# Routing of a two-layer transformer: slots named by a product and gathered per expert, outputs scattered to token rows, the shared down product behind the experts

### What is the reference?

```python
x = x + attention_a(layernorm(x))      # 1024 tokens, H=256, 16 heads of 16, causal, rope
x = x + ffn(layernorm(x))
x = x + attention_b(layernorm(x))
x = x + ffn(layernorm(x))              # the same weights of ffn both times

def ffn(x):                            # E=16 experts, K=2, I=176, CAPACITY=128, IS=352
    scores = softmax(x @ gate_w.T)
    topk_w, topk_idx = top_k(scores, K)
    flat_idx = topk_idx.reshape(-1)
    order = argsort(flat_idx); sorted_e = flat_idx[order]; sorted_t = order // K
    counts = bincount(flat_idx, length=E); starts = cumsum(counts) - counts
    pos = arange(T * K) - starts[sorted_e]
    buf = zeros((E, CAPACITY, H)).at[sorted_e, pos].set(x[sorted_t], mode='drop')
    expert_out = einsum('eci,eih->ech', silu(buf @ w_gate) * (buf @ w_up), w_down)
    gathered = expert_out[sorted_e, pos]         # pos beyond the end reads slot 127
    out_flat = zeros((T * K, H)).at[order].set(gathered)
    y = (out_flat.reshape(T, K, H) * topk_w[..., None]).sum(axis=1)
    return y + (silu(x @ ws_gate) * (x @ ws_up)) @ ws_down
```

### Which lines change?

For each choice and token tile VectorE makes a 128 by 128 matrix that is one where a column's number is the token's rank, and sixteen accumulated matmuls of it with a table of row and tile numbers give, for every slot of every expert, the number of its token. With it GpSimd gathers one expert's slots directly from the normalised rows, which the sync queue has stored to DRAM, and, when an expert's output is ready, scatters it to rows of the table `y_dram`, ordered by choice and token. Eight gathers are issued ahead; after them a scatter and a gather alternate. The sync queue then loads each tile's two rows per token with a plain DMA. Choices beyond an expert's capacity are added by a small matmul of their weights with row 127 of every expert. The shared down product with this matmul stands behind the experts, and its additions to x go to the end of the layer and the start of the next. The output buffers are eight instead of four. The diff, cut to its core:

```diff
+EO_BUFS = 8
+TAKE_AHEAD = 8
+DOWN_BANKS = [0, 1, 2, 3, 6, 7, 0, 1]
+DOWN_FIRST = 4
...
+        PICK = TOPK * NT
+        picks = parts_all[:, 3 * S:3 * S + PICK * P // 2].bitcast(BF16).rearrange("p (n s) -> p n s", n=PICK)
...
-        slots_dram = nc.dram_tensor("slots_dram", (E * CAP, H), F32, kind="Internal").ap()
-        eo_dram = nc.dram_tensor("eo_dram", (E * CAP, H), F32, kind="Internal").ap()
+        xn_dram = nc.dram_tensor("xn_dram", (S, H), F32, kind="Internal").ap()
+        y_dram = nc.dram_tensor("y_dram", (TOPK * S, H), F32, kind="Internal").ap()
...
-                sp.wait_ge(scattered, (l + 1) * TOPK * NT * 16)
-                for n in range(4):
-                    sp.dma_start(slots[:, 4 * n:4 * n + 4, :],
-                                 slots_dram[n * 4 * P:(n + 1) * 4 * P, :].rearrange("(e p) d -> p e d", p=P)
-                                 ).then_inc(slots_loaded[n], 16)
+                for t in range(NT):
+                    sp.wait_ge(xn_ready, (2 * l + 1) * NT + t + 1)
+                    sp.dma_start(xn_dram[t * P:(t + 1) * P, :], xn[:, t, :]).then_inc(xn_stored, 16)
                 for e in range(E):
                     sp.wait_ge(eo_ready, l * E + e + 1)
-                    sp.dma_start(eo_dram[e * CAP:(e + 1) * CAP, :], eo[e % 4]).then_inc(eo_stored[e % 4], 16)
+                    sp.dma_start(eo_last[e:e + 1, :], eo[e % EO_BUFS][CAP - 1:CAP, :]).then_inc(last_loaded[e % EO_BUFS], 16)
+                for n in range(EO_BUFS):
+                    sp.wait_ge(eo_stored[n], 16 * (l + 1) * E // EO_BUFS)
+                for t in range(NT):
+                    sp.dma_start(gathered[:, :, t, :],
+                                 y_dram[:, :].rearrange("(k t p) d -> t p k d", k=TOPK, t=NT)[t]).then_inc(got[t], 16)
...
-            def gather(l, t):
-                for k in range(TOPK):
-                    nc.gpsimd.indirect_dma_start(
-                        out=gathered[:, k, t, :], out_offset=None, in_=eo_dram,
-                        in_offset=bass.IndirectOffsetOnAxis(ap=get_at[:, k, t:t + 1], axis=0)
-                    ).then_inc(got[t], 16)
+            def take(l, e):
+                nc.gpsimd.indirect_dma_start(
+                    out=slots[:, e, :], out_offset=None, in_=xn_dram,
+                    in_offset=bass.IndirectOffsetOnAxis(ap=take_at[:, e:e + 1], axis=0)
+                ).then_inc(slot_loaded[e], 16)
+            def give(l, e):
+                pool.wait_ge(eo_ready, l * E + e + 1)
+                nc.gpsimd.indirect_dma_start(
+                    out=y_dram, out_offset=bass.IndirectOffsetOnAxis(ap=give_at[:, e:e + 1], axis=0),
+                    in_=eo[e % EO_BUFS], in_offset=None, bounds_check=TOPK * S - 1, oob_is_err=False
+                ).then_inc(eo_stored[e % EO_BUFS], 16)
...
-                    if l > 0 and t + GATHERED < NT:
-                        gather(l - 1, t + GATHERED)
...
+                pool.wait_ge(xn_stored, 16 * NT * (l + 1))
                 pool.wait_ge(slots_known, l + 1)
+                for e in range(TAKE_AHEAD):
+                    take(l, e)
                 if l == 0:
-                    pool.wait_ge(slots_zeroed, 16 * 8)
-                else:
-                    for n in range(4):
-                        pool.wait_ge(slots_loaded[n], 16 * l)
-                for t in range(NT):
-                    for k in range(TOPK):
-                        nc.gpsimd.indirect_dma_start(
-                            out=slots_dram, out_offset=bass.IndirectOffsetOnAxis(ap=put_at[:, k, t:t + 1], axis=0),
-                            in_=xn[:, t, :], in_offset=None, bounds_check=E * CAP - 1, oob_is_err=False
-                        ).then_inc(scattered, 16)
-                for n in range(4):
-                    pool.wait_ge(eo_stored[n], 16 * (l + 1) * E // 4)
-            for t in range(NT):
-                gather(LAYERS - 1, t)
+                    pool.wait_ge(y_zeroed, 16 * 8)
+                pool.wait_ge(give_known, l + 1)
+                for e in range(E):
+                    give(l, e)
+                    if e + TAKE_AHEAD < E:
+                        take(l, e + TAKE_AHEAD)
...
-                        if i >= 4:
-                            act.wait_ge(eo_stored[i % 4], 16 * (i // 4))
-                        nc.scalar.copy(eo[(e - 3) % 4], bank(6 + i % 2)[:, 0:H]).then_inc(eo_ready, 1)
+                        if i >= EO_BUFS:
+                            act.wait_ge(eo_stored[i % EO_BUFS], 16 * (i // EO_BUFS))
+                            act.wait_ge(last_loaded[i % EO_BUFS], 16 * (i // EO_BUFS))
+                        nc.scalar.copy(eo[(e - 3) % EO_BUFS], bank(6 + i % 2)[:, 0:H]).then_inc(eo_ready, 1)
...
+            def add_shared(l, t):
+                i = l * NT + t
+                dve.wait_ge(shared_down, i + 1)
+                nc.vector.tensor_tensor(x_sb[:, t, :], x_sb[:, t, :], bank(DOWN_BANKS[t])[:, 0:H],
+                                        ALU.add).then_inc(shared_added, 1)
             def combine(l, t):
-                dve.wait_ge(got[t], 16 * TOPK * (l + 1))
+                dve.wait_ge(shared_added, l * NT + t + 1)
+                dve.wait_ge(got[t], 16 * (l + 1))
                 for k in range(TOPK):
                     last = nc.vector.scalar_tensor_tensor(out=x_sb[:, t, :], in0=gathered[:, k, t, :],
-                                                          scalar=topw[:, k, t:t + 1], in1=x_sb[:, t, :],
+                                                          scalar=w_in[:, k, t:t + 1], in1=x_sb[:, t, :],
                                                           op0=ALU.mult, op1=ALU.add)
...
+                nc.vector.tensor_scalar(named[:, :, :, 0:E], hot[:, :, :, :], row[:, 0:1], None, ALU.mult)
+                nc.vector.tensor_tensor(named[:, :, :, E:], hot[:, :, :, :],
+                                        tile_no[:, :, :, :].to_broadcast([P, TOPK, NT, E]), ALU.mult).then_inc(named_ready, 1)
...
-                nc.vector.tensor_scalar(slot0[:, :, :], key[:, :, :], -float(CAP), float(E * CAP), ALU.mult, ALU.add)
-                nc.vector.tensor_scalar(slot1[:, :, :], rank[:, :, :], float(CAP), float(4 * E * CAP), ALU.is_ge, ALU.mult)
-                settle(nc.vector.tensor_scalar(slot2[:, :, :], rank[:, :, :], float(CAP - 1), None, ALU.min))
-                nc.vector.tensor_tensor(get_at[:, :, :], slot0[:, :, :], slot2[:, :, :], ALU.add)
-                settle(nc.vector.tensor_tensor(slot1[:, :, :], slot1[:, :, :], rank[:, :, :], ALU.add))
-                nc.vector.tensor_tensor(put_at[:, :, :], slot0[:, :, :], slot1[:, :, :], ALU.add).then_inc(slots_known, 1)
+                for n in range(PICK):
+                    k, t = divmod(n, NT)
+                    nc.vector.tensor_scalar(picks[:, n, :], col[:, :], rank[:, k, t:t + 1], None,
+                                            ALU.is_equal).then_inc(picks_ready, 1)
+                shared_inner(l, 2)
+                shared_inner(l, 3)
+                dve.wait_ge(who_done, l + 1)
+                settle(nc.vector.tensor_copy(who[:, :], bank(3)[:, 0:2 * E]))
+                settle(nc.vector.scalar_tensor_tensor(out=code[:, :], in0=who[:, E:], scalar=float(P), in1=who[:, 0:E],
+                                                      op0=ALU.mult, op1=ALU.add))
+                nc.vector.tensor_scalar(second[:, :], code[:, :], float(P + S), -float(S), ALU.is_ge, ALU.mult)
+                settle(nc.vector.tensor_scalar(source[:, :], code[:, :], -float(P), 0.0, ALU.add, ALU.max))
+                nc.vector.tensor_tensor(take_at[:, :], source[:, :], second[:, :], ALU.add).then_inc(slots_known, 1)
+                nc.vector.tensor_scalar(empty[:, :], code[:, :], float(P), float(4 * TOPK * S), ALU.is_lt, ALU.mult)
+                settle(nc.vector.tensor_scalar(inside[:, :, :], rank[:, :, :], float(CAP), None, ALU.is_lt))
+                nc.vector.tensor_tensor(give_at[:, :], source[:, :], empty[:, :], ALU.add).then_inc(give_known, 1)
+                settle(nc.vector.tensor_tensor(w_in[:, :, :], topw[:, :, :], inside[:, :, :], ALU.mult))
+                settle(nc.vector.tensor_tensor(w_over[:, :, :], topw[:, :, :], w_in[:, :, :], ALU.subtract))
+                shared_inner(l, 4)
+                settle(nc.vector.tensor_tensor(over[:, :, :, :], hot[:, :, :, :],
+                                               w_over[:, :, :].rearrange("p k (t e) -> p k t e", e=1)
+                                               .to_broadcast([P, TOPK, NT, E]), ALU.mult))
+                nc.vector.tensor_tensor(over[:, 0], over[:, 0], over[:, 1], ALU.add).then_inc(over_ready, 1)
+                shared_inner(l, 5)
+                dve.wait_ge(overT_done, l + 1)
+                nc.vector.tensor_copy(over_T[:, :, :].rearrange("e (b t) s -> e b (t s)", b=2),
+                                      banks[0:E, 6:8, :]).then_inc(overT_ready, 1)
...
+                    if l > 0:
+                        add_shared(l - 1, DOWN_FIRST + t)
```

(144 more changed lines are left out.)

### What does the profiler show before the change?

The page is one execution under the profiler, slowest core; times in us unless marked ns, Lnnn a source line. Parts: engine busy times, 40 slices in busy tenths (PEclk is TensorE's granted clock), DMA queues, the critical chain, the costliest instruction groups (busy, mean ns, idle before and its releaser), DMA issues.

```text
span 629.6 us, 9903 instructions
## 1 busy us (share of the span) xinstructions
PE 525.2 (83%) x3169; PEld 275.9 (44%) x3169; DVE 348.5 (55%) x1040; ACT 305.0 (48%) x510; POOL 199.2 (32%) x348
## 2 busy tenths in 40 slices
PE   7787899999989997995557878999999999979920
PEld 5555233333227645773235542333332384557710
DVE  4687988878206732221667879878770185212223
ACT  3788256666783310341146781766668632113300
POOL 4644022222332263002775430313132141700044
PEclk9899779989999999998788995899999999979975
DMA  9200000303046224112210000003033170241134
GB/s 305 72 2 2 3 0 3 104 3 104 4 138 190 68 77 159 58 52 76 65 33 18 2 1 2 2 3 104 4 104 110 36 203 12 104 145 50 52 102 131
DMA packets 36113, 42.53 MB, mean 68 GB/s; under 512 B 5638, under 2 KB 33145, under 8 KB 36064
## 3 DMA queue, kind: packets, MB, share of 16 engines
q1 hardware_dynamic: 32720, 33.22, 17.2%
q0 software_dynamic: 3072, 8.16, 4.1%
q10 hardware_dynamic: 272, 0.52, 0.2%
HBM read 30.20 MB, written 11.53 MB: 66 GB/s over the span
## 4 chain that ended last, share of the span: by engine, by line
PE 57%; POOL 11%; issue 10%; DVE 10%; ACT 7%; DMA 4%; SPq 0%; POOLq 0%; ACTq 0%; DVEq 0%
PE banks L978 10%; PE banks L938 10%; PE banks L962 9%; PE banks L1203 7%; POOL probs L500 5%; PE banks L1221 4%; ACT probs L595 4%; POOL slots_dram L556 3%; PE banks L989 3%; PE banks L1058 2%; PE banks L1153 2%; PE banks L1027 2%; DVE stage L843 1%; DVE dump L742 1%; PE banks L999 1%
## 5 line engine op out<-in xcount | busy, mean ns | idle before, releaser
L742 DVE CUSTOM_DVE_ANT_0 dump<-banks,mask 128x128 bf16<-128x128 f32 (+3 forms) x256 | 118.4, 485 | 23.8 <-PE banks L938 22.8
L938 PE MATMUL banks<-arena 96*128 96x512 bf16 (+3 forms) x384 | 115.4, 353 | 15.6 <-DVE rowmax_a L746 9.0
L595 ACT ACTIVATE probs<-banks 128x1024 f32<-128x1024 f32 (+3 forms) x128 | 100.8, 841 | 46.5 <-PE banks L962 45.7
L962 PE MATMUL banks<-arena 99*128 99x512 bf16 (+3 forms) x384 | 96.1, 341 | 5.6 <-ACT probs L595 4.2
L746 DVE TENSOR_REDUCE rowmax_a<-banks 128x1 f32<-128x512 f32 x128 | 88.1, 688 | 16.4 <-PE banks L938 15.9
L938 PEld LDWEIGHTS banks<-arena 96*128 96x128 bf16 x384 | 37.5, 100 | 73.6 <-issue 51.4
L500 POOL DMA_INDIRECT probs<-eo_dram,get_at x32 | 32.0, 999 | 110.8 <-DMA eo_dram<-stage 102.3
L487 POOL TENSOR_SCALAR_AFFINE_SELECT probs<-probs 128x256 f32<-128x256 f32 x80 | 32.3, 409 | 101.1 <-ACT probs L595 100.5
L962 PEld LDWEIGHTS banks<-arena 99*128 99x128 bf16 x384 | 28.4, 100 | 77.2 <-ACT probs L595 47.6
L978 PE MATMUL banks<-probs,arena 128*32 128x512 f32 (+3 forms) x512 | 56.7, 515 | 0.3 <-ACT norms L601 0.3
L595 ACT ACTIVATE stage<-banks 128x1024 f32<-128x1024 f32 (+2 forms) x64 | 45.3, 762 | 15.1 <-PE banks L962 15.0
(11 more groups left out here) (113 smaller groups left out, 754.7 us busy)
## 6 DMA issues: line engine op xcount, KB each, us to landing
arena<-wgu_dram SPq DMA_DIRECT2D x32, 352.0 KB
arena<-wdown_dram SPq DMA_DIRECT2D x32, 176.0 KB
probs<-slots_dram SPq DMA_DIRECT2D x8, 512.0 KB, 5.4
eo_dram<-stage SPq DMA_DIRECT2D x32, 128.0 KB, 1.7
slots_dram<-o_tok SPq DMA_DIRECT2D x8, 256.0 KB, 6.2
x_sb<-x_dram SPq DMA_DIRECT2D x8, 128.0 KB, 4.6
out_dram<-x_sb SPq DMA_DIRECT2D x8, 128.0 KB, 1.9
wsgu_sb<-wsgu_dram SPq DMA_DIRECT2D x1, 704.0 KB, 6.1
```

Source lines behind the costliest of these rows:

```text
L595: nc.scalar.activation(probs(n, pair)[:, :, 0:width], banks[:, pass2_bank(u):pass2_bank(u) + 2, 0:width], ACT.Exp, scale=HD ** -0.5).then_ ...
L742: nc.vector.tensor_tensor_reduce(out=dump[:, n % 2, 0:width], in0=scores, in1=mask[:, HALF - width:HALF], scale=1.0, scalar=NEG, op0=ALU.a ...
L938: nc.tensor.matmul(bank(b)[:, 0:width], heads(0, g * GH + j)[0:SR, t * P:(t + 1) * P], heads(1, g * GH + j)[0:SR, first:first + width], st ...
L962: last = nc.tensor.matmul(bank(pass2_bank(u) + j)[:, 0:width], heads(1, h)[0:SA, kt * P:(kt + 1) * P], heads(0, h)[0:SA, q0:q0 + width], s ...
```

### What were the times without the change?

| | before |
|---|---|
| median of 3 runs | 630.33 us (628.93 to 630.75) |
| the profiled execution | span 629.6 us |
| TensorE busy | 525.2 us (83%) |
| VectorE busy | 348.5 us (55%) |
| ScalarE busy | 305.0 us (48%) |
| GpSimd busy | 199.2 us (32%) |
| chain that ended last | PE 57%, POOL 11%, issue 10%, DVE 10%, ACT 7%, DMA 4% |

### Faster or slower?

Faster: a run takes 6.7% less time than it did.

The changed kernel takes 587.29 us (median of four runs, 586.69 to 589.76) against 629.67 us before in the same comparison: ratio 0.9329, 95% interval 0.9304 to 0.9355. The profiled execution spans 588.0 us; the one of before spans 629.6.

The account below looks back on a forecast made before the run. Experts were held by sixteen GpSimd scatters with reload, the shared down product close behind; the end by sixteen gathers. Gains 28 + 8 + 2 + 6 = 44 us, less 2 for unforeseen waits, gave 588 us, range 577 to 602.

Parts of the forecast that it names:

- Experts 14 us earlier in each layer, 28 in all: Start of the experts: without scatters, reload and shared down product in front, they start near 235.5 us, 14 us less per layer.
- One gather and one scatter per expert would keep up: Expert loop: first gather issued near 230 us, landed by 234; later ones at 1.28 us stay ahead of an expert's 2.5.
- The strongest way to the other side: Expert loop: alternating gathers and scatters, 2.56 us a pair, starve experts by over 3 us each; 635 us; slower given 0.03.
- The end 8 us shorter, set by the last scatter, the loads and VectorE's sums: After the last expert output: scatter 4.5 us, first load 2.5, weighted sums, additions and store take 20 instead of 28 us.
- The boundary 1 to 2 us shorter: Between the layers: the first rope product of layer 1 should come 1 to 2 us earlier.
- 6 of the 9 us of the rope products back: Rope products, 41.1 us in layer 0, 50.1 in layer 1: without gathers on GpSimd, 6 of these 9 us return.
- Two us taken off for waits not foreseen: Whole kernel: 2 us subtracted from the summed gain of 44 us for waits not foreseen.

### Why was the prediction right, and where it was not?

The main cause of the 42 us: the experts start 14.8 and 14.7 us earlier, since neither the token scatter with its reload nor the shared down product stands in front of them any more. From the copy of the logits, where the routing begins, to the first transpose of an expert's rows it takes 22.2 us instead of 37. Two kernels with one of the parts each show that it needs both. With the down product put back in front of the experts, the changed kernel took 606.5 us and this stretch 34.9 us; with only the down product moved behind the experts, the kernel before took 630.7 us (ratio 1.0015) and the stretch stayed at 36.9 us, TensorE idling for 15.9 of them. Before, two chains of nearly the same length ran side by side there, GpSimd's scatters with their reload to 249.4 us and TensorE's products to 245.5, and cutting one only uncovers the other. Over both layers the start of the experts gained 0.3 us by moving the down product alone, 4.1 by the rest alone, and 29.5 by both.

The steps of the prediction. The end is the stretch from the last expert output to the end of the kernel, the boundary that from the last expert output of layer 0 to the first rope product of layer 1.

- **Experts 14 us earlier in each layer, 28 in all.** The cause was right, and 29.5 us were measured; the first gather is issued at 229.0 us where 230 was forecast. One reading under it was wrong: I took 234.8 us for the end of the shared up products before the change, but that is the start of the down product. The up products had ended at 233.4, and TensorE then waited 1.40 us for VectorE's last part of them. The first expert does not need that part (the second waits 0.40 us for it), so this wait goes too. It pays for most of what naming the slots (0.55 us of TensorE) and transposing the weights of the choices beyond the capacity (1.04 us) cost, and the experts start 0.9 us sooner after the logits than the forecast of 235.5 us meant (22.2 us, not 23.1).
- **One gather and one scatter per expert would keep up.** Right. GpSimd is busy 25.7 us of the 41 us of experts and TensorE idle for 0.4. The strongest way to the other side, alternating gathers and scatters that starve the experts by over 3 us each, did not come about. Its sum did not come out either: 3 us for each of 32 experts are 96 us, and 635 us lie only 47 above the forecast.
- **The end 8 us shorter, set by the last scatter, the loads and VectorE's sums.** Too large, and the wrong engine: 6.0 us. I took the down product to lie beneath the transfers. It does not, for it carries the product of the choices beyond the capacity (the overflow product) with it: 5.19 us and 1.92 us for the first four tiles and 2.12 us for each other one, so TensorE works until 581.3 us, 15 us beyond the last expert output, and the weighted sums of the last four tiles wait for it. With the overflow product left out, the kernel took 582.3 us and the end was 18.4 us instead of 21.9, set by the load of the token rows and VectorE's sums as forecast (20). I had named this product among what is added and given it no time of its own.
- **The boundary 1 to 2 us shorter.** Missed: 0.1 us, where the sum had taken 2. It is the same mistake: TensorE's products end at 290.2 us while the first normalised tile has been ready since 285.3. Without the overflow product the boundary was 15.9 us instead of 18.1.
- **6 of the 9 us of the rope products back.** The rope products of layer 1 took 50.1 us from first to last before, those of layer 0 41.1. The mechanism was right and the size too large: 4.3 us (50.1 to 45.8). That the gathers on GpSimd paced this stage is shown by the kernel before with plain loads of rows in order in their place, the gathering left out: 44.9 us, and 608.1 us in all, so even without any gather only 5.2 us come back. The 41.1 us of layer 0 are not reached in any of these kernels; that it is VectorE's weighted sums, ten instructions of them in this stage of layer 1, that hold the rest is likely, but no run shows it.
- **Two us taken off for waits not foreseen.** They had another source. The experts gained 4.4 us that no term foresaw (1.6 and 2.8), and the stretch from the last rope product to the logits of layer 1, attention above all, was 3.4 us longer in the profiled execution (164.0 us, before 160.6), at a mean granted clock of 0.93 instead of 0.95. It belongs to this execution and is no cost of the change: the same stretch took 160.8 us in the changed kernel without the overflow product and 160.9 with the down product back in front, and the other three executions of the changed kernel were 2.3 to 3.1 us shorter than the profiled one. Why the clock was lower in this one, the runs do not show.

The forecast of 588 us lies within a microsecond of the measured 587.3, and that is in part luck, for not each term was right. For the end, the boundary and the rope products together 16 us were forecast and 10.4 measured, 5.6 too few; the 2 us taken off, the 4.4 us of shorter experts and the 1.5 us more at their start made up for it, less the 3.4 us of the attention stage.

**The granted clock.** Before, TensorE waited 3.9 us for the reload in front of the experts; the first four slot transposes took 1.09 us in layer 1 and 0.63 in layer 0, and the mean granted clock over the experts was 0.96 of 2.4 GHz in layer 0 and 0.93 in layer 1. At the start of the experts it stood near its lower level, 0.5 or 1.2 GHz, and then at full, as windows of 2 us over layer 0 show (the clock is the third number from the end):

```profile
250.00:252.00 2.00, 1.76 (x4) 1.18 (x4) 0.00 (x0) 0.52 (x2) 0.00 (x0) 0.55 1.10 348
252.00:254.00 2.00, 2.00 (x6) 1.18 (x5) 0.34 (x1) 0.69 (x2) 0.00 (x0) 0.59 0.53 167
254.00:256.00 2.00, 2.00 (x11) 1.38 (x10) 0.67 (x2) 0.69 (x2) 0.00 (x0) 1.00 0.00 0
```

After, TensorE comes from the up products without such a wait, the clock is 1.00, and the experts take 41 us instead of 42.6 and 43.9. With the down product back in front, and no such wait ahead of the experts either, the clock was 1.00 and the experts took 41.0 us; with only the down product moved behind, and a wait of 15.9 us, it was 0.95 and they took 43, so the fourfold wait cost hardly more. Why the same wait of 3.9 us left 0.96 in layer 0 and 0.93 in layer 1, no run shows. In each of these executions the length of the stretch times its clock is 40.8 to 41.1 us. By the Trainium skill ("TensorE: Matmul & The Clock Gate", Part 1) the array's clock is halved or full by how busy it has lately been; these four kernels agree, for it fell where TensorE had waited ahead of the experts, rose again under them, and stayed full where it had not waited.

**What a row of an indirect DMA shows.** Each scatter or gather stands in the trace as a row of mostly 0.94 to 1.01 us, and back to back they are 0.30 us apart, while the data land 2.4 us (the scatters of tokens) or 2.8 us (the gathers) after the issue, by the profile's list of DMA issues. The Trainium skill ("Perfetto Trace Analysis", section "DMA Instruction — SWDGE (GPSIMD)") says that such a row ends when the descriptors have been written and not when the data have moved; the trace agrees in that the data land well over a microsecond behind the row's end. Sixteen scatters cost GpSimd 16 x 1.28 = 20.5 us, and the sixteen gathers of the old end 19.8 (604.2 to 624.0 us). The gathers, and not the bytes, made up 11.3 us of the old end: with plain loads of the same size, rows in order, it took 16.6 us instead of 27.9.

### What carries over to other kernels?

Where two chains end within a few microseconds of each other ahead of a stage, price their removal together and not one by one: here moving the product alone gave nothing, the rest of the change alone 23 us (4 of them at the start of the experts), and both together 42 (29.5 of them there). Let a consumer wait for its own first tile and not for a finished table (the first expert's gather is issued at 229.0 us and lands about 2.7 us later, while from the first of sixteen scatters to the first reloaded rows it took from 223.6 to 249.4 us), and issue irregular DMAs where GpSimd would otherwise idle, as one per expert beneath the expert loop; a plain load by another queue should do the rest. Work that is moved behind a stage must be priced there with everything that now hangs on it, for it becomes the new end as soon as the transfers above it get short.

### What was not expected?

- The overflow product contracts over 16 partitions only, and the down product over 128 or 96 in each of its matmuls, yet an instruction of the one costs as much as one of the other: 1.92 us for eight (0.24 each) beside 5.19 us for twenty-four (0.22 each). In the kernel with the down product in front, where TensorE had paused 2.2 us for the last rows, the sixteen took 7.16 us, at a mean granted clock of 0.50 (589.6 to 596.9 us).
- GpSimd is barely behind at the end, although the last two outputs come only 0.9 us apart and a scatter takes it 1.28: the last one starts at 567.47 us, 1.3 us after the last output (566.1).
